# Eight-core vision tower: attention and expert stages issued in another order on every engine

## Chip, cores and metric

The kernel runs on one Trainium2 chip, on all 8 cores at once. Each core computes four of the 32 images by itself; no core waits for another. The time is that of the slowest core, in device microseconds (us). Lower is better.

## What is computed

Four post-norm blocks over (32 images, 37 tokens, 256 features), all in float32:

```python
h = tokens(x)                                   # 36 patches of 768 values @ W + b, a class token, positions
h = layernorm(h + attn0(h))                     # 16 heads of 16, causal softmax, output projection
h = layernorm(h + ffn0(h))                      # 8 experts of 256x256, top 2 per token, capacity C
h = layernorm(h + attn1(h))                     # 16 heads, 64 wide: q, k, v are 1024 wide, causal
h = layernorm(h + ffn1(h))                      # square(relu(xq @ Gq.T)) * (xq @ Uq.T), then @ Dq.T
# in ffn1 each row of x and of the hidden values is rounded to 8 bits by its own largest value,
# and each weight matrix to -1, 0, 1 times the mean of its absolute values
```

## The kernel before

**Tiling.** A core's four images are two pairs g = 0, 1. One pair is a 101-row tile: 37 tokens, a gap up to row 64, 37 tokens. The scores of attention are computed for two half sets of heads, b = 0, 1. PSUM has eight banks, and the table `FILLINGS` (line 73) lists in PE's order which product fills which bank. `claim` (line 303) takes the next entry, demands that it is the one asked for, and makes PE wait until the previous holder of the bank has been read out.

**Order of the work.** There is no planner. Each engine has one list of calls written out by hand, and runs it strictly in that order: PE from line 700, ACT from line 890, DVE from line 1214, POOL from line 1346, the DMA issues of SP from line 355. Engines meet only at semaphores. All input DMAs are issued by SP in one row in the first 19 us; 12 MB are moved.

**Calls that the change moves.**

- `project0` (420) multiplies for q and then k of the first attention. ACT's `keep_q0` (790) copies q out with one instruction; DVE's `keep_k0_of` (963) copies k out twice, one call for each half of the heads. `scores0` (455) waits for q and for both k copies. `masks` (447) writes the causal mask into the score banks first.
- `row_max` (974) takes the row maximum and subtracts it (DVE), `exponentials` (801) is ACT's. `p_flip` (478) transposes the probabilities by eight multiplications with the identity; each `keep_pt` copies half of them out, one on ACT (805), one on DVE (981). `values0` (432) makes v, copied half by `keep_v0` on ACT, half on DVE (968).
- `mix0(b, g)` (492) multiplies probabilities and values with 16 small multiplications a call. `normalise0` (995) on DVE divides and frees the result for `out0_flip` (511), whose copy feeds `out0` (522). `residual0(g)` (516) adds h in the same bank ahead of `out0`.
- `spread_flip` (567) and `combine` (587) bring the experts' results back to their tokens. `size_sum` (863, ACT) sums absolute weights; `sum_sizes` (692, PE) adds over partitions; `ternary_mean` and `ternary_inverse` (1191, 1196, DVE) make mean and inverse; `ternary_round` (870, ACT) and `ternary_keep` (1207, DVE) round. The banks of `sum_sizes` are freed only by `ternary_mean`.
- `norm1_front` (1104) and `norm1_back` (1108) are the second layer norm, with one POOL power in between (line 1322). `h2_flip` (595) transposes its output, after six filler multiplications (`keep_warm`, 397) where g = 0; ACT's `keep_h2t` (830) and DVE's `h2t_low` (1032) copy it. `values1(g, u)` (602) makes v with a weight split in two parts, u for a half of the columns; `project1(f)` (613) makes q and k in eight pieces, f = 0 waiting for `keep_h2t` of both pairs.
- `share_rows` (985, DVE) divides the second attention's probabilities before they are flipped. `mix1(b)` (625) mixes, `keep_o1t` (849, 1048) copies out on both engines, `residual1` (642) adds, `out1` (648) projects in two halves of the contraction.

Of the kernel before, what the change touches and what calls it, by code (L numbers as in the profile page):

```python
# [25 lines left out]
D = 256  # L26
# [44 lines left out]


FILLINGS = (
    ("tok", 0, 0), ("tok", 1, 1), ("q0", 0, 2), ("k0", 0, 3), ("s0", 0, 4, 5), ("s0", 1, 6, 7), ("v0", 0, 0),
    ("pt0", 0, 2, 3), ("y0", 0, 1), ("pt0", 1, 4, 5), ("y0", 1, 6), ("o0", 0, 7), ("o0", 1, 0), ("t0", 0, 2), ("t0", 1, 3),
    ("h1t", 0, 4), ("h1t", 1, 5), ("logit", 0, 7), ("logit", 1, 0), ("acc", 0, 2), ("acc", 1, 3), ("place", 0, 1),
# [7 lines left out]
    ("down", 0, 1), ("down", 1, 7))  # L84
# [4 lines left out]
def vit_tower(nc, consts, xw, qk0w, v0w, o0w, we, qk1w, v1w, o1w, wg, wu, wd, out):  # L89
    ctx = ExitStack()  # L90
    with ctx:
# [262 lines left out]
        @block.sync  # L354
        def _(sp):
            for i in range(len(CHUNKS)):
                c = slice(CHUNK_AT[i], CHUNK_AT[i + 1])
                sp.dma_start(xw_t[:, c, :], xw[:, c, :]).then_inc(w_in[f"xw{i}"], 16)  # L358
            sp.dma_start(cst[:, :], consts).then_inc(w_in["const"], 16)
            for i, kind in enumerate(("q0", "k0")):  # L360
                c = slice(i * D, (i + 1) * D)
                sp.dma_start(qk0w_t[:, :, c], qk0w[:, :, c]).then_inc(w_in[kind], 16)
            sp.dma_start(v0w_t, v0w).then_inc(w_in["v0"], 16)
            sp.dma_start(o0w_t, o0w).then_inc(w_in["o0"], 16)
            sp.dma_start(v1w_raw, v1w).then_inc(w_in["v1"], 16)
            for j in range(4):
                c = slice(1024 * j, 1024 * j + 1024)
                sp.dma_start(we_raw[:, c], we[:, c]).then_inc(w_in[f"we{j}"], 16)
            sp.dma_start(ff_raw[0][:, :], wg).then_inc(w_in["gate"], 16)
            sp.dma_start(qk1w_t[:, :, 0:W1], qk1w[:, :, 0:W1]).then_inc(w_in["qk1a"], 16)  # L370
            sp.dma_start(ff_raw[1][:, :], wu).then_inc(w_in["up"], 16)
            sp.dma_start(qk1w_t[:, :, W1:], qk1w[:, :, W1:]).then_inc(w_in["qk1b"], 16)
            sp.dma_start(ff_raw[2][:, :], wd).then_inc(w_in["down"], 16)
            sp.dma_start(o1w_raw, o1w).then_inc(w_in["o1"], 16)
            for g in range(PAIRS):
                sp.wait_ge(out_ready, g + 1)
                sp.dma_start(out[g], res[g][:, :]).then_inc(out_done, 16)
            sp.wait_ge(out_done, 16 * PAIRS)

        @block.tensor  # L380
        def _(pe):
# [15 lines left out]
            def keep_warm(n, bank):  # L397

                for _ in range(n):
                    mm(bank[:, :].rearrange("p (r n) -> p r n", r=4), ones_b[:, :], ones_b[:, :].unsqueeze(1).to_broadcast([128, 4, 128]))  # L400
# [19 lines left out]
            def project0(kind, at):  # L420
                ps = claim(pe, kind)
                pe.wait_ge(w_in[kind], 16)
                for k in range(KD):
                    pe.wait_ge(drained["tok"], k + 1)
                    for m in range(KD):

                        c = at + m * 128
                        last = mm(ps[:, m * T:(m + 1) * T].rearrange("p (i s) -> p i s", s=S), qk0w_t[:, k, c:c + 128],
                                  packed(h0t[:, k, :]), k == 0 and m == 0, k == KD - 1 and m == KD - 1)
                last.then_inc(full[kind], 1)  # L430
# [61 lines left out]
            def mix0(b, g):  # L492

                if b == 0:
                    claim(pe, "o0", g)
                ps = bank_of("o0", g)
                pe.wait_ge(drained["v0"], 2)
                pe.wait_ge(v0_ones, 3)
                pe.wait_ge(gaps_ready, 2)
                pe.wait_ge(pt_even[0], b + 1)  # L500
                pe.wait_ge(pt_odd[0], b + 1)
                w = 2 * (D0 + 1)
                for n in range(4 * b, 4 * b + 4):
                    j, t = n // 2, n % 2
                    for a in range(IMG):
                        i = IMG * g + a
                        last = mm(ps[side(a, SLOT), n * w:(n + 1) * w], pt[:, 4 * j + i, side(t, SLOT)], v0[0:GT, i, n, :])
                if b == 1:
                    last.then_inc(full["o0"], 1)

            def out0_flip(g):
                ps = claim(pe, "t0", g)
                pe.wait_ge(drained["o0"], g + 1)
                flip(ps, o0[g], KD).then_inc(full["t0"], 1)

            def residual0(g):

                ps = claim(pe, "y0", g)
                for k in range(KD):
                    mm(ps[0:GT, k * 128:(k + 1) * 128], h0t[:, k, tokens(g)], ident, k == 0, False)  # L520
# [66 lines left out]
            def combine(g):  # L587

                pe.wait_ge(drained["gt"], g + 1)
                pe.wait_ge(ys_ready[g], 1)  # L590
                for u in range(2):
                    last = mm(bank_of("acc", g)[0:GT, 0:D], spread_t[g][:, u, :], ys[g][:, u, :], False, u == 1)
                last.then_inc(full["acc"], 1)

            def h2_flip(g):
                ps = claim(pe, "h2t", g)
                if g == 0:
                    keep_warm(WARM_NORM, ps)
                pe.wait_ge(h2_ready, g + 1)
                flip(ps, h2[g], KD).then_inc(full["h2t"], 1)  # L600
# [91 lines left out]
            def sum_sizes(i):  # L692

                ps = claim(pe, "wsum", i)
                pe.wait_ge(ones_ready, 1)
                pe.wait_ge(wabs_ready, 2 * i + 2)
                for half in range(2):
                    last = mm(ps[:, 0:1], ones[:, :], wabs[:, 2 * i + half:2 * i + half + 1], half == 0, half == 1)
                last.then_inc(full["wsum"], 1)
# [2 lines left out]
            warm_up()  # L702
            embed()
            keep_warm(WARM_Q, banks[7])
            project0("q0", 0)
            project0("k0", D)
            pe.wait_ge(tables_ready, 6)
            masks(0, 0)
            masks(0, 1)
# [1 line left out]
            scores0(1)  # L711
            values0()
            p_flip(0, 0)
            residual0(0)
            p_flip(0, 1)
            residual0(1)
            mix0(0, 0)
            mix0(0, 1)
            mix0(1, 0)
            mix0(1, 1)  # L720
            out0_flip(0)
            out0_flip(1)
            out0(0)
            out0(1)
# [9 lines left out]
            experts(1)  # L734
            spread_flip(0)
            spread_flip(1)
            sum_sizes(0)
            combine(0)
            combine(1)
            h2_flip(0)  # L740
            values1(0, 0)
            values1(0, 1)
            h2_flip(1)
            for f in range(4):
                project1(f)
            masks(1, 0)
# [7 lines left out]
            values1(1, 0)  # L754
            values1(1, 1)
            mix1(0)
            residual1(0)
            residual1(1)
            p_flip(1, 1)
            sum_sizes(2)  # L760
            out1(0, 0, 4)
            out1(1, 0, 4)
# [23 lines left out]
        def _(act):  # L786
# [124 lines left out]
            keep_spread(1)  # L911
            size_sum(0, 1)
            size_sum(1, 0)
            ternary_round(0, 0)
            keep_h2t(0)
            ternary_round(0, 1)
            keep_v1(0, 0)
            keep_h2t(1)
            keep_v1(0, 1)
            keep_qk1(0)  # L920
            keep_qk1(1)
# [33 lines left out]
        def _(dve):  # L955
# [278 lines left out]
            dve.wait_ge(rest_ready, 6)  # L1234
            row_max(0, 0)
            row_max(0, 1)
            keep_v0(1)
            keep_pt(0, 0)
            keep_pt(0, 1)
            normalise0(0)  # L1240
            normalise0(1)
# [13 lines left out]
            v1w_low(0)  # L1255
            v1w_low(1)
            keep_ys()
            ternary_mean(0)
            ternary_inverse(0)
            norm1_front(0)  # L1260
            norm1_back(0)
            norm1_front(1)
            h2t_low(0)
            norm1_back(1)
            h2t_low(1)
            ternary_keep(0)
            row_max(1, 0)
            share_rows(0)
            ternary_mean(1)
            ternary_inverse(1)  # L1270
            row_max(1, 1)
            share_rows(1)
            keep_pt(1, 0)
            gu_sizes()
            keep_o1t(0)
            keep_pt(1, 1)
            ternary_mean(2)
            ternary_inverse(2)
            ternary_keep(1)
            ternary_keep(2)  # L1280
            keep_o1t(1)
            norm2_stats(0)
            norm2_centre(0)
            norm2_size(0)
# [167 lines left out]
```

## Time and profile before

| | us |
|---|---|
| time before, median of 3 runs | 108.13 (107.48 to 108.47) |
| the profiled execution, its own time | 108.42 |
| span of its slowest core (core 5) | 106.5 |
| spans of the eight cores | 102.4 to 106.5 |
| busy in core 5: PE / DVE / ACT / POOL | 83.6 / 53.8 / 39.5 / 12.4 |
| granted clock of TensorE, mean of a core | 0.938 to 0.972 |

The span runs from the first to the last instruction of a core. The time of the same execution is 1.9 us longer. A row of the profile names a line of the kernel, the engine, the operation, and `out<-in` by the program's names. Nearly all multiplications have line 383 (a helper), so groups are told apart by tiles; a transpose has line 393 or 488. Names with the same storage are shown by it: `space_w` is a first-layer weight or the second layer's v, `space_xw` is the second layer's q and k, `space_vo` the weight of its output projection. A granted clock of 1.00 is 2.4 GHz, 0.50 is 1.2 GHz.

### The profile page before, as it was taken

The numbers are of one execution on the slowest core, as the hardware profiler recorded it, in microseconds if no ns is written. First come the engines' busy times: TensorE is split into PE (matmuls) and PEld (weight loads), VectorE is DVE, ScalarE is ACT, GpSimd is POOL, SyncE is SP. The second block draws the span as 40 slices with busy tenths as digits, with TensorE's granted clock in tenths as the row PEclk, the third lists the DMA queues.
The fourth block names the chain that finished last, engine by engine and source line by source line (L and its number), as shares of the span: only waits on it lengthen the run. The fifth ranks groups of instructions, "written<-read, shape, count | busy, mean of one in ns | idle before, by whom it ended". The sixth has DMA issues, their size and how long they took to land.

```text
span 106.5 us, 2304 instructions; the slowest of 8 cores (102.4 to 106.5 us)
## 1 busy us (share of the span) xinstructions
PE 83.6 (79%) x937; PEld 63.2 (59%) x937; DVE 53.8 (50%) x144; ACT 39.5 (37%) x70; POOL 12.4 (12%) x37
## 2 busy tenths in 40 slices
PE   5969679897969495868899669949997996997800
PEld 5956369695636472725697567649765743444700
DVE  1000536933355693353342632653871188899951
ACT  5000010714114355926476635663711002794000
POOL 7900000000220000021000000000000046400040
PEclk9999999997699999999999999997559999999995
DMA  2989999999999985000000000000000000000002
GB/s 27 281 211 271 365 351 318 305 303 301 297 323 289 260 329 228 40 0 0 0 6 3 0 6 0 0 6 0 0 0 6 0 0 0 0 0 0 0 6 95
DMA packets 3690, 12.33 MB, mean 116 GB/s; under 512 B 352, under 2 KB 1504, under 8 KB 3040
## 3 DMA queue, kind: packets, MB, share of 16 engines
q1 hardware_dynamic: 3680, 12.19, 36.8%
q8 instruction: 7, 0.11, 0.5%
q14 instruction: 3, 0.02, 0.1%
HBM read 11.92 MB, written 0.26 MB: 114 GB/s over the span
## 4 chain that ended last, share of the span: by engine, by line
PE 46%; DVE 25%; DMA 8%; ACT 8%; issue 7%; SPq 2%; POOL 1%; POOLq 1%; DVEq 0%
PE psum L383 40%; DMA cst<-in_consts 8%; PE psum L488 3%; PE psum L393 3%; DVE hmax L1152 2%; DVE p L978 2%; DVE nmax L976 2%; ACT p L803 2%; DVE stats L1004 2%; SPq L358 2%; DVE psums L988 1%; DVE p L992 1%; ACT space_qk L881 1%; DVE space_vo L1148 1%; POOL rstd L1322 1%
## 5 line engine op out<-in xcount | busy, mean ns | idle before, releaser
L1322 POOL TENSOR_TENSOR rstd<-var_eps,mhalf 101x1 f32<-101x1 f32 x8 | 4.5, 559 | 83.0 <-DVE var_eps L1014 59.6
L383 PE MATMUL psum<-ones_b 128*128 128x512 bf16 x44 | 11.1, 379 | 0.0
L383 PE MATMUL psum<-h2t,space_qk 128*128 128x148 f32 x64 | 8.8, 292 | 2.3 <-DVE wmean L1194 1.7
L383 PE MATMUL psum<-space_vo,o1t 128*101 128x256 f32 x32 | 9.9, 478 | 0.6 <-DVE o1t L1050 0.6
L383 PEld LDWEIGHTS psum<-h2t,space_qk 128*128 128x128 f32 x64 | 8.2, 188 | 2.6 <-DVE wmean L1194 2.0
L383 PEld LDWEIGHTS psum<-space_vo,o1t 128*101 128x101 f32 x32 | 6.8, 218 | 3.1 <-DVE o1t L1050 0.7
L873 ACT ACTIVATE ff_raw<-ff_raw,magic_t,winv 128x1024 f32<-128x1024 f32 x6 | 7.3, 1235 | 0.7 <-DVE winv L1198 0.6
L383 PE MATMUL psum<-space_xw 64*37 64x37 f32 (+1 forms) x152 | 5.7, 216 | 1.8 <-DMA space_xw<-in_xw 1.2
L976 DVE TENSOR_REDUCE nmax<-psum 101x16 f32<-101x592 f32 x4 | 3.1, 772 | 7.8 <-PE psum L383 7.8
L383 PEld LDWEIGHTS psum<-ones_b 128*128 128x128 bf16 x44 | 4.3, 99 | 3.9
L383 PEld LDWEIGHTS psum<-space_xw 64*37 64x37 f32 (+1 forms) x152 | 4.6, 124 | 3.1 <-DMA space_xw<-in_xw 1.9
L867 ACT ACTIVATE wq<-ff_raw 128x1024 bf16<-128x1024 f32 x6 | 6.3, 1052 | 0.0
L1004 DVE BATCH_NORM_STATS2 stats<-psum 101x6 f32<-101x256 f32 x6 | 2.6, 429 | 5.6 <-PE psum L383 5.6
L803 ACT ACTIVATE p<-p 101x592 f32<-101x592 f32 x4 | 2.9, 713 | 6.1 <-DVE p L978 6.1
L1225 DVE TENSOR_SCALAR cst<-cst 128x36 f32<-128x36 f32 x2 | 0.5, 238 | 8.8 <-DMA cst<-in_consts 8.8
L383 PE MATMUL psum<-ones_b,few_ones 128*32 128x64 bf16 x72 | 3.9, 239 | 1.1 <-DVE ones_b L1215 1.1
L788 ACT ACTIVATE q<-psum 128x296 f32<-128x296 f32 x1 | 0.4, 417 | 11.7 <-PE psum L383 11.7
L788 ACT ACTIVATE space_xw<-psum 128x296 f32<-128x296 f32 x8 | 3.3, 413 | 3.8 <-PE psum L383 3.7
L383 PE MATMUL psum<-wq,xqt 128*101 128x512 bf16 x16 | 3.8, 380 | 1.1 <-DVE xqt L1143 1.0
L488 PE MATMUL psum<-cst,p 101*101 101x101 f32 x32 | 4.1, 279 | 0.5 <-ACT p L803 0.4
L383 PEld LDWEIGHTS psum<-ones_b,few_ones 128*32 128x32 bf16 x72 | 3.8, 130 | 1.1 <-DVE ones_b L1215 1.1
L383 PE MATMUL psum<-we_raw,xs 128*32 128x256 f32 x64 | 3.7, 380 | 0.8 <-issue 0.8
(163 smaller groups left out, 160.2 us busy)
## 6 DMA issues: line engine op xcount, KB each, us to landing
we_raw<-in_we SPq DMA_DIRECT2D x4, 512.0 KB, 13.1
space_qk<-in_qk1w SPq DMA_DIRECT2D x2, 1024.0 KB, 24.1
space_vo<-in_v1w SPq DMA_DIRECT2D x1, 1024.0 KB, 11.3
ff_raw<-in_wg SPq DMA_DIRECT2D x1, 1024.0 KB, 16.8
ff_raw<-in_wu SPq DMA_DIRECT2D x1, 1024.0 KB, 22.7
ff_raw<-in_wd SPq DMA_DIRECT2D x1, 1024.0 KB, 27.0
space_vo<-in_o1w SPq DMA_DIRECT2D x1, 1024.0 KB, 27.0
space_xw<-in_xw SPq DMA_DIRECT2D x2, 404.0 KB, 4.9
```

Source lines behind the costliest of these rows:

```text
L358: sp.dma_start(xw_t[:, c, :], xw[:, c, :]).then_inc(w_in[f"xw{i}"], 16)
L383: return nc.tensor.matmul(o, l, r, start=first, stop=last)
L393: last = nc.tensor.transpose(ps[0:size, i * step:i * step + GT], src[:, i * size:(i + 1) * size], (ident if id_ is None else id_)[0:GT, 0:GT])
L488: last = nc.tensor.transpose(banks[BANKS_OF[kind, b][m // 4]][0:GT, m % 4 * GT:(m % 4 + 1) * GT], pairs_of[:, m, 0:GT], ident[0:GT, 0:GT])
L788: return nc.scalar.activation(o, i, ACT.Copy, scale=scale)
L803: nc.scalar.activation(p[b][:, :, 0:S], p[b][:, :, 0:S], ACT.Exp).then_inc(p_exp[layer], 1)
L867: nc.scalar.activation(wq[:, i, c], ff_raw[i][:, c], ACT.Abs, accum_out=wabs[:, 2 * i + half:2 * i + half + 1]).then_inc(wabs_ready, 1)
L873: nc.scalar.activation(x, x, ACT.Identity, scale=winv[:, i:i + 1], bias=magic_t[:, :]).then_inc(wround, 1)
L976: nc.vector.tensor_reduce(nmax[b][:, :, :], half_banks(f"s{layer}", b), AX.X, ALU.max, negate=True).then_inc(nmax_ready[layer], 1)
L978: nc.vector.tensor_tensor(score_rows(b), half_banks(f"s{layer}", b), nmax[b][:, :, :].unsqueeze(3).to_broadcast([GT, 2, 8, S]), ALU.add).t ...
L1004: nc.vector.bn_stats(stats[g][:, i, :], src).then_inc(ln_stats[i], 1)
L1322: nc.gpsimd.tensor_tensor(rstd[g][:, i:i + 1], var_eps[g][:, i:i + 1], mhalf[0:GT, :], ALU.pow).then_inc(ln_rstd[i], 1)
```

## The change

The calls are put in another order on SP, PE, ACT and DVE, and the bank table follows. No instruction is added or removed, and none has another shape.

- k's weight DMA and k's projection go ahead of q's.
- Both `p_flip` of layer 0, then the four `mix0`, then `residual0(0)`, `out0_flip(0)`, `residual0(1)`, `out0_flip(1)`. On DVE `keep_pt(0, 0)` goes ahead of `keep_v0(1)`.
- `sum_sizes(0)` goes behind both `combine`. On DVE its mean and inverse go behind `norm1_front(1)`; on ACT the first `ternary_round` goes behind `keep_h2t(0)`, the second behind `keep_h2t(1)`.
- `h2_flip(1)` goes between the two halves of `values1(0, ...)`.
- On DVE `ternary_mean(1)` and `ternary_inverse(1)` go ahead of `share_rows(0)`, `keep_pt(1, 0)` ahead of `share_rows(1)`, `keep_o1t(1)` ahead of `ternary_keep(2)`. On PE `p_flip(1, 1)` goes ahead of both `residual1`.

```diff
--- before.py
+++ after.py
@@ -71,14 +71,14 @@
 
 
 FILLINGS = (
-    ("tok", 0, 0), ("tok", 1, 1), ("q0", 0, 2), ("k0", 0, 3), ("s0", 0, 4, 5), ("s0", 1, 6, 7), ("v0", 0, 0),
-    ("pt0", 0, 2, 3), ("y0", 0, 1), ("pt0", 1, 4, 5), ("y0", 1, 6), ("o0", 0, 7), ("o0", 1, 0), ("t0", 0, 2), ("t0", 1, 3),
+    ("tok", 0, 0), ("tok", 1, 1), ("k0", 0, 3), ("q0", 0, 2), ("s0", 0, 4, 5), ("s0", 1, 6, 7), ("v0", 0, 0),
+    ("pt0", 0, 2, 3), ("pt0", 1, 4, 5), ("o0", 0, 7), ("o0", 1, 0), ("y0", 0, 1), ("t0", 0, 2), ("y0", 1, 6), ("t0", 1, 3),
     ("h1t", 0, 4), ("h1t", 1, 5), ("logit", 0, 7), ("logit", 1, 0), ("acc", 0, 2), ("acc", 1, 3), ("place", 0, 1),
     ("xs", 0, 4, 5), ("ye", 0, 6), ("ye", 1, 7), ("gt", 0, 0), ("gt", 1, 1), ("wsum", 0, 4),
-    ("h2t", 0, 6), ("v1", 0, 7), ("v1", 1, 0), ("h2t", 1, 4),
-    ("qk1", 0, 5), ("qk1", 1, 1), ("qk1", 2, 2), ("qk1", 3, 3), ("s1", 0, 6, 7), ("wsum", 1, 0), ("qk1", 4, 4), ("qk1", 5, 5),
+    ("h2t", 0, 6), ("v1", 0, 7), ("h2t", 1, 5), ("v1", 1, 0),
+    ("qk1", 0, 4), ("qk1", 1, 1), ("qk1", 2, 2), ("qk1", 3, 3), ("s1", 0, 6, 7), ("wsum", 1, 0), ("qk1", 4, 5), ("qk1", 5, 4),
     ("qk1", 6, 0), ("qk1", 7, 1), ("s1", 1, 2, 3), ("pt1", 0, 6, 7), ("v1", 2, 4), ("v1", 3, 5), ("ot1", 0, 0, 1),
-    ("y1", 0, 6), ("y1", 1, 7), ("pt1", 1, 2, 3), ("wsum", 2, 4), ("ot1", 1, 4, 5),
+    ("pt1", 1, 2, 3), ("y1", 0, 6), ("y1", 1, 7), ("wsum", 2, 4), ("ot1", 1, 4, 5),
     ("xqt", 0, 0), ("gu", 0, 1), ("gu", 1, 2), ("gu", 2, 3), ("gu", 3, 4), ("xqt", 1, 5),
     ("gu", 4, 0), ("gu", 6, 7), ("gu", 5, 1), ("gu", 7, 2), ("hqt", 0, 3), ("hqt", 1, 4), ("hqt", 2, 5), ("hqt", 3, 0),
     ("down", 0, 1), ("down", 1, 7))
@@ -357,7 +357,7 @@
                 c = slice(CHUNK_AT[i], CHUNK_AT[i + 1])
                 sp.dma_start(xw_t[:, c, :], xw[:, c, :]).then_inc(w_in[f"xw{i}"], 16)
             sp.dma_start(cst[:, :], consts).then_inc(w_in["const"], 16)
-            for i, kind in enumerate(("q0", "k0")):
+            for i, kind in ((1, "k0"), (0, "q0")):
                 c = slice(i * D, (i + 1) * D)
                 sp.dma_start(qk0w_t[:, :, c], qk0w[:, :, c]).then_inc(w_in[kind], 16)
             sp.dma_start(v0w_t, v0w).then_inc(w_in["v0"], 16)
@@ -702,8 +702,8 @@
             warm_up()
             embed()
             keep_warm(WARM_Q, banks[7])
+            project0("k0", D)
             project0("q0", 0)
-            project0("k0", D)
             pe.wait_ge(tables_ready, 6)
             masks(0, 0)
             masks(0, 1)
@@ -711,14 +711,14 @@
             scores0(1)
             values0()
             p_flip(0, 0)
-            residual0(0)
             p_flip(0, 1)
-            residual0(1)
             mix0(0, 0)
             mix0(0, 1)
             mix0(1, 0)
             mix0(1, 1)
+            residual0(0)
             out0_flip(0)
+            residual0(1)
             out0_flip(1)
             out0(0)
             out0(1)
@@ -734,13 +734,13 @@
             experts(1)
             spread_flip(0)
             spread_flip(1)
-            sum_sizes(0)
             combine(0)
             combine(1)
+            sum_sizes(0)
             h2_flip(0)
             values1(0, 0)
+            h2_flip(1)
             values1(0, 1)
-            h2_flip(1)
             for f in range(4):
                 project1(f)
             masks(1, 0)
@@ -754,9 +754,9 @@
             values1(1, 0)
             values1(1, 1)
             mix1(0)
+            p_flip(1, 1)
             residual1(0)
             residual1(1)
-            p_flip(1, 1)
             sum_sizes(2)
             out1(0, 0, 4)
             out1(1, 0, 4)
@@ -911,11 +911,11 @@
             keep_spread(1)
             size_sum(0, 1)
             size_sum(1, 0)
+            keep_h2t(0)
             ternary_round(0, 0)
-            keep_h2t(0)
-            ternary_round(0, 1)
             keep_v1(0, 0)
             keep_h2t(1)
+            ternary_round(0, 1)
             keep_v1(0, 1)
             keep_qk1(0)
             keep_qk1(1)
@@ -1234,8 +1234,8 @@
             dve.wait_ge(rest_ready, 6)
             row_max(0, 0)
             row_max(0, 1)
+            keep_pt(0, 0)
             keep_v0(1)
-            keep_pt(0, 0)
             keep_pt(0, 1)
             normalise0(0)
             normalise0(1)
@@ -1255,30 +1255,30 @@
             v1w_low(0)
             v1w_low(1)
             keep_ys()
-            ternary_mean(0)
-            ternary_inverse(0)
             norm1_front(0)
             norm1_back(0)
             norm1_front(1)
+            ternary_mean(0)
+            ternary_inverse(0)
             h2t_low(0)
             norm1_back(1)
             h2t_low(1)
             ternary_keep(0)
             row_max(1, 0)
-            share_rows(0)
             ternary_mean(1)
             ternary_inverse(1)
+            share_rows(0)
             row_max(1, 1)
+            keep_pt(1, 0)
             share_rows(1)
-            keep_pt(1, 0)
             gu_sizes()
             keep_o1t(0)
             keep_pt(1, 1)
             ternary_mean(2)
             ternary_inverse(2)
             ternary_keep(1)
+            keep_o1t(1)
             ternary_keep(2)
-            keep_o1t(1)
             norm2_stats(0)
             norm2_centre(0)
             norm2_size(0)
```

## Rows read from the trace of the kernel before

**Rows 1.** Cores: span and mean granted clock of each core.
```profile
core 3: 105.6 us, clock 0.941
core 5: 106.5 us, clock 0.939
core 6: 102.7 us, clock 0.972
```

**Rows 2.** The page, core 5: granted clock in 40 slices of 2.66 us, tenths.
```profile
PEclk9999999997699999999999999997559999999995
```

**Rows 3.** Timeline of core 5, first attention: start, duration, engine, line, operation, count, [idle before].
```profile
12.56 2.26 PE L383 MATMUL psum<-h0t,space_w 128*128 128x148 f32 x16 [0.96 <-DVE h0t L960]
13.91 0.42 ACT L788 ACTIVATE q<-psum 128x296 f32<-128x296 f32 x1 [11.69 <-PE psum L383]
...
14.86 0.96 DVE L965 TENSOR_SCALAR k_of<-psum,cst 128x296 f32<-128x296 f32 x2 [2.23 <-PE psum L383]
...
15.96 1.07 PE L383 MATMUL psum<-k_of,q 32*37 32x74 f32 x64 [0.62 <-DVE k_of L965]
```

**Rows 4.** Timeline of core 5, probabilities to output projection.
```profile
21.55 0.60 PE L383 MATMUL psum<-cst,h0t 128*101 128x128 f32 x4
...
22.08 2.06 PE L383 MATMUL psum<-v,pt 101*64 101x34 f32 x64
...
24.58 0.36 PE L393 MATMUL psum<-cst,o 101*128 101x101 f32 x2 [0.44 <-DVE o L1000]
...
25.55 3.42 PE L383 MATMUL psum<-space_w,o0t 128*101 128x256 f32 x8
```

**Rows 5.** Timeline of core 5, experts' combination to second attention.
```profile
41.20 0.57 ACT L788 ACTIVATE spread_t<-psum 128x202 f32<-128x202 f32 x2 [1.43 <-PE psum L393]
...
42.95 0.58 PE L383 MATMUL psum<-wabs,ones 128*128 128x1 f32 x4 [1.61 <-ACT wq L867]
...
43.39 1.95 PE L383 MATMUL psum<-ys,spread_t 128*101 128x256 f32 x8
...
45.17 1.46 PE L383 MATMUL psum<-ones_b 128*128 128x512 bf16 x6
...
46.88 0.39 PE L393 MATMUL psum<-cst,h 101*128 101x101 f32 x2 [0.25 <-DVE h L1019]
...
52.12 4.29 PE L383 MATMUL psum<-h2t,space_qk 128*128 128x148 f32 x32 [0.52 <-ACT h2t L788]
```

**Rows 6.** Timeline of core 5, second attention: scores, mean of weights, flips, mix.
```profile
60.13 0.77 DVE L988 TENSOR_REDUCE psums<-p 101x16 f32<-101x592 f32 x1 [0.78 <-ACT p L803]
...
62.12 2.29 PE L383 MATMUL psum<-h2t,space_qk 128*128 128x148 f32 x16 [1.74 <-DVE wmean L1194]
...
68.12 0.77 DVE L988 TENSOR_REDUCE psums<-p 101x16 f32<-101x592 f32 x1 [0.78 <-ACT p L803]
...
70.74 1.16 PE L383 MATMUL psum<-pt,space_w 37*64 37x37 f32 x64 [1.34 <-DVE pt L983]
```

**Rows 7.** Timeline of core 6, the same mix to the third norm.
```profile
70.32 1.16 PE L383 MATMUL psum<-pt,space_w 37*64 37x37 f32 x64 [1.35 <-DVE pt L983]
...
77.81 0.69 DVE L1212 TENSOR_SCALAR wq<-wq 128x2048 bf16<-128x2048 bf16 x1
...
80.95 0.43 DVE L1004 BATCH_NORM_STATS2 stats<-psum 101x6 f32<-101x256 f32 x1 [2.06 <-PE psum L383]
```

**Rows 8.** Core 3's 31.7 to 41.0 us: stretch, length, busy by engine, PEclk, DMA share.
```profile
31.70:41.00 9.30, 7.96 (x61) 4.80 (x63) 5.21 (x16) 2.73 (x5) 0.00 (x0) 0.50 0.97 284
```

**Rows 9.** Timeline of core 2: output projection and mix of the second attention.
```profile
24.46 1.94 PE L383 MATMUL psum<-space_w,o0t 128*101 128x256 f32 x8
...
68.20 1.16 PE L383 MATMUL psum<-pt,space_w 37*64 37x37 f32 x64 [1.35 <-DVE pt L983]
```

**Rows 10.** Timeline of core 3: the same two.
```profile
25.26 1.94 PE L383 MATMUL psum<-space_w,o0t 128*101 128x256 f32 x8
...
73.18 1.16 PE L383 MATMUL psum<-pt,space_w 37*64 37x37 f32 x64 [1.35 <-DVE pt L983]
```

## Prediction

> **What bounds the kernel now.** I read the cores first: the slowest, core 5, spans 106.5 us, and others 102.4 to 105.6 with the same program [rows 1]. Then the chain of waits: PE holds 46% of it and DVE 25%, passing the work to each other, so an order can only win where one of them stands idle for the other. The DMA load ends near 42 us, and no DMA row stands in the chain after the embedding's. Then the timeline, stage by stage, for such idle times [rows 3 to 7], and last the granted clock [rows 2], because it explains the cores' differences. In core 5 it falls to 0.50 twice, near 25 and near 73 us.
>
> **What a fall of the clock costs.** Core 2 takes 1.94 us for the output projection at full clock, core 5 3.42 [rows 4, 9]. From the start of that projection to the mix of layer 1 core 2 needs 68.20 - 24.46 = 43.74 and core 5 70.74 - 25.55 = 45.19, so the first fall costs 1.45 [rows 4, 6, 9]. From that mix to the end core 5 needs 106.5 - 70.74 = 35.8 and core 6, which has no fall there, 102.7 - 70.32 = 32.4: the second fall costs 3.4 [rows 1, 6, 7]. Core 3 has neither. It falls once, later than the first place, in the router and expert stage: 0.50 all over 31.7 to 41.0 us [rows 8]. It needs 73.18 - 25.26 = 47.92 against core 2's 43.74, so this third place costs 4.2 [rows 9, 10]. Core 5 without falls would span 106.5 - 1.45 - 3.4 = 101.65.
>
> **The change, part by part.** No instruction is added, so every term is an idle time that goes.
>
> *Scores of layer 0.* Before, k is ready on PE at 14.84 and DVE's two copies (14.86 plus 0.96) are last; scores start at 15.96. With k first, the copies run beside q's products, at about 13.7 to 14.7. What is late next is q's copy: 14.86 plus 0.42, plus 0.14 to PE, gives 15.42. The masks, which end near 15.34, fit in. Gain 0.54 [rows 3]. The swap of the two weight DMAs, of equal size and next to each other in SP's list, is counted as nothing, since the projections swap too; if the second came late, the whole 0.54 would go. Bounds 0 to 0.96.
>
> *Mix of layer 0.* The four instructions of residual0(1) push the mix from about 21.65 to 22.08: they go behind it, gain 0.43 [rows 4]. residual0(0) filled a time in which PE waited for the exponentials. It now takes the 0.44 us in which PE waits for the division ahead of out0_flip(0), and residual0(1) the same wait ahead of out0_flip(1), where about 0.05 sticks out. The v copy behind keep_pt(0, 0) ends at about 21.5 old time plus 0.14; it just holds back no one. If it does, the cost is that copy, 0.6. Net 0.37. Bounds -0.2 to 0.45. First attention together: **0.91**.
>
> *Combination.* combine(0) waits behind the weight sizes, which wait for ACT's sum; it starts at 43.39. Its own last input is spread_t at 41.54 (two copies, the first half of 0.57 and its write), so it can start at 41.68: 1.71 earlier [rows 5]. The size products (0.58) and the six filler products (1.46) now stand between combine(1) and h2_flip(0). They end near 45.3, and h2 is ready at 46.88 - 1.71 = 45.17, so 0.15 is lost: the flip comes 1.56 earlier. Mean and inverse on DVE fall in POOL's and the flip's time; two short operations, 0.35, ahead of h2t_low(0) end as ACT's copies end. Both ACT roundings now stand behind copies; the first waits for the inverse anyway. If DVE were late here, up to 0.35 would go.
>
> *Second flip between the halves.* Before, flip, copy and handover (0.69) stood between the last value product and project1(0) at 52.12. Now the copy of pair 1 runs under the second half of values1(0, ...), 1.4 us long, behind ACT's copy of 0.60. The rounding that used to stand ahead of it is moved behind. Gain 0.65 [rows 5]. Bounds 0 to 0.69. Both together: **2.2**.
>
> *Mean of the weights ahead of share_rows(0).* PE stood 1.74 us for the bank that ternary_mean(1) frees, up to 62.12 [rows 6]. The mean and inverse need 0.35, and DVE is idle 0.78 just ahead of share_rows(0), so they are free there. PE goes on at 60.38; ACT's copy of qk1(6) starts when its weight sum ends at 61.86, still before the next is ready. Bounds 1.0 (ACT's copies late) to 1.74. I take **1.75** with the rounding, since scores follow as before.
>
> *keep_pt(1, 0) ahead of share_rows(1).* The copy takes 0.57, and DVE is idle 0.78 ahead of share_rows(1) for the exponentials. It moves into that hole. PE's idle 1.34 ahead of mix1(0) goes, for the value products end at 69.40 [rows 6]. p_flip(1, 1) needs share_rows(1), ready at 69.99 old time; mix1(0) lasts until 70.5 and hides that, by 0.5. Without that cover 0.6 would return. keep_o1t(1) ahead of ternary_keep(2) saves 0.12, the time by which the clip (77.81 plus 0.69) reached past the mix in core 6. The two clips, 1.95 us, then fill the 2.06 idle ahead of the third norm's statistics [rows 7], with 0.1 to spare: cost 0 to 0.4. Bounds of both 0.7 to 1.5, taken **1.45**.
>
> Sum at unchanged clock: 0.91 + 2.2 + 1.75 + 1.45 = **6.3 us**, between 2 and 6.6 by the bounds.
>
> **The clock.** Before its first fall PE did small-tile mix products and then waited twice around out0_flip. The residuals now fill both waits, and I take this fall as gone. Before the second fall PE idled 1.34, did small-tile products, and only then larger ones; the idle goes, and I take this fall as gone too. The router stage is not changed. Core 3 fell there, after it had no fall at the first place; the cores that now lose the first fall come into that stage as core 3 did. Slots there are narrow products between waits for DVE and POOL. So I expect that in most executions some core falls there and pays 4.2. A core like core 5 then spans 101.65 - 6.3 + 4.2 = 99.55. The eight cores start the output projection up to 1.27 apart (core 5 last), and which one falls is open, so I take off half of that: 98.9. The profiled execution is 108.42 - 106.5 = 1.9 longer than its span, and 0.3 above the median of the runs, which I leave aside. That gives **100.8 us**, chance 0.45; its own range is 98.5 to 102.
>
> **Rivals.**
>
> - *No fall at all* (0.30). For it speaks that six of eight cores got through the router stage; against it, that the first fall covers five of these. 101.65 - 6.3 + 1.9 = 97.3.
> - *The falls stay as they were* (0.08). The small-tile products are the same as before, and if those alone bring the clock down, both remain: 106.5 - 6.3 + 1.9 = 102.1.
> - *The clock falls earlier, at the flips* (0.07). Between values0 and the mix PE now does nothing but two times eight transposes and a wait; residual0, which stood beside them, is gone. If transposes carry little for the clock, it falls before the mix and lasts through the projection, like the second fall: 101.65 - 6.3 + 3.4 + 1.9 = 100.7. Rows show a full clock over this stretch before, with residual0 in it [rows 2]. The Trainium skill, "TensorE: Matmul & The Clock Gate", Part 4: PE-mode transpose, says that transposes do not count as work of the engine as other products do; by that this change takes away the stretch's only counted products.
> - *The idle times return elsewhere* (0.07), the change not doing what it says: the two large terms of the second attention meet a late copy of ACT. With half the gain, 106.5 - 3.15 - 4.85 + 4.2 + 1.9 = 104.6.
> - *Slower than before* (0.03): the clock, once down at the mix of layer 0, does not come back. Core 3 pays 4.2 for 9.3 us or somewhat more, about 0.42 per us at 0.50. To eat up the 11.15 us between 106.5 and 95.35 it must stay low for 26 us, from the mix to layer 1's projections; if it stays low for 35 us the time is 97.3 + 14.7 = 112. The wait for the POOL power and the router's narrow products speak for it, the filler products against it, which bring the clock back in every core.
>
> **How the numbers follow.** The first five cases lie between 97.3 and 104.6. 96.8 to 103.4 holds the first four with their errors and leaves out the last two. A measurement of this kernel can tell about 1% from no change, 107.05 to 109.2: the late-copy case reaches it only at its end, 0.02; slower 0.02; faster 0.96.
>
> **What would show it.** PE's idle before the score products of layer 0 with ACT's q copy as its end; combine ahead of the size products, starting 1.6 us after the experts' last product or less; no idle with wmean as its end in project1, and none with the DVE pt copy ahead of mix1(0). The granted clock: full at the layer-0 output projection and at the mix of layer 1, and in the slowest core 0.50 in the router stage. Full clock there in all cores would make it the 97.3 case. Idle of PE by h2t, space_xw or p in those places would prove my covers wrong, and a low clock ahead of mix0 the claim about residuals.

## The result and the profile after

The changed kernel takes 99.6 us (median, 97.05 to 101.48) against 108.76 for the kernel before in the same comparison; the ratio is 0.905, 95% interval 0.899 to 0.912. That ratio is taken from fast runs alone, of these six 97.05 and 97.54, so it is smaller than 99.6 over 108.76; the repeat below gives 0.929. The profiled execution took 97.54 us, its slowest core spans 95.6.

The cores of that execution, to be held against [rows 1]:

```profile
core 0: 93.4 us, clock 0.999
core 3: 95.6 us, clock 0.965
core 5: 95.4 us, clock 0.981
core 6: 92.9 us, clock 0.996
```

Core 0 ran at full clock all through its work. Core 5 before the change would have spanned 101.65 without its two falls.

The timeline of core 3 after the change, first attention, answering to [rows 3, 4]:

```profile
11.89 2.29 PE L383 MATMUL psum<-h0t,space_w 128*128 128x148 f32 x16 [0.30 <-DVE h0t L960]
...
13.21 0.96 DVE L965 TENSOR_SCALAR k_of<-psum,cst 128x296 f32<-128x296 f32 x2 [1.31 <-PE psum L383]
...
14.28 0.42 ACT L788 ACTIVATE q<-psum 128x296 f32<-128x296 f32 x1 [12.06 <-PE psum L383]
14.75 0.91 PEld L383 LDWEIGHTS psum<-k_of,q 32*37 32x37 f32 x64 [0.34 <-ACT q L788]
14.76 1.08 PE L383 MATMUL psum<-k_of,q 32*37 32x74 f32 x64
...
20.46 2.14 PE L383 MATMUL psum<-v,pt 101*64 101x34 f32 x64
...
22.53 0.68 PE L383 MATMUL psum<-cst,h0t 128*101 128x128 f32 x4
...
23.05 0.35 PE L393 MATMUL psum<-cst,o 101*128 101x101 f32 x2
...
23.92 1.94 PE L383 MATMUL psum<-space_w,o0t 128*101 128x256 f32 x8
```

k's two copies now run beside q's products, the weight load of the scores waits for ACT's q copy, and the residual stands where PE waited for DVE's division. The output projection runs at full clock, 1.94 us.

The same core, combination to mix of layer 1, answering to [rows 5, 6]:

```profile
40.19 1.97 PE L383 MATMUL psum<-ys,spread_t 128*101 128x256 f32 x8 [0.26 <-ACT spread_t L788]
...
41.99 0.50 PE L383 MATMUL psum<-wabs,ones 128*128 128x1 f32 x4
42.36 1.46 PE L383 MATMUL psum<-ones_b 128*128 128x512 bf16 x6
43.70 0.39 PE L393 MATMUL psum<-cst,h 101*128 101x101 f32 x2
...
48.26 4.21 PE L383 MATMUL psum<-h2t,space_qk 128*128 128x148 f32 x32
...
54.17 4.29 PE L383 MATMUL psum<-h2t,space_qk 128*128 128x148 f32 x32
...
55.32 0.15 DVE L1194 TENSOR_SCALAR wmean<-psum 128x1 f32<-128x1 f32 x1
...
61.31 0.57 DVE L983 COPY pt<-psum 101x404 f32<-101x404 f32 x1
...
63.38 1.16 PE L383 MATMUL psum<-pt,space_w 37*64 37x37 f32 x64
```

combine now ends its wait with spread_t, not with the weight sum. Pieces 4 to 7 of project1 run as one block of 32 at 54.17, where before two blocks of 16 stood apart (58.11 and 62.12 in core 5). The wmean row, at 55.32, stands behind the subtraction of the row maximum and ahead of `share_rows(0)`, and the mix has no idle time ahead of it. What is left of the clock shows in two stretches of core 3: full in the first attention, half at the experts.

```profile
17.00:20.50 3.50, 2.59 (x32) 2.14 (x29) 2.92 (x5) 2.29 (x4) 0.00 (x0) 1.00 0.99 302
...
34.50:37.70 3.20, 3.20 (x38) 1.99 (x32) 2.56 (x3) 0.62 (x3) 0.00 (x0) 0.50 1.08 301
```

Start to start, the stages have the same length in every core within 0.1 us where the clock is full, so they can be compared (before core 5 or the named core, after core 3):

| stage | before | after | gain |
|---|---|---|---|
| first projection to scores | 15.96 - 12.56 = 3.40 | 14.76 - 11.89 = 2.87 | 0.53 |
| scores to output projection | 9.59 | 9.16 | 0.43 |
| combine to h2_flip | 3.49 | 3.51 | -0.02 |
| experts' end to combine | 2.55 | 0.75 | 1.80 |
| first value product to project1(0) | 3.69 | 3.01 | 0.68 |
| project1(0) to the second score products | 12.79 | 10.71 | 2.08 |
| those to mix1(0) | 5.83 | 4.41 | 1.42 |
| mix1(0) to the second out1 (before: core 6) | 8.62 | 8.48 | 0.14 |

Together 7.06 us at unchanged clock.

### The profile page after: what moved, and what is told of

It is laid out like the page before. It is cut to its first block, busy times and chain, and to the rows that moved or that the text cites. A ratio compares the mean times of both kernels' runs of the same rounds, so it can differ in the third digit from the quotient of the medians.

```text
span 95.6 us, 2304 instructions; the slowest of 8 cores (92.9 to 95.6 us)
## 1 busy us (share of the span) xinstructions
PE 80.4 (84%) x937; PEld 61.9 (65%) x937; DVE 53.5 (56%) x144; ACT 39.1 (41%) x70; POOL 12.4 (13%) x37
## 4 chain that ended last, share of the span: by engine, by line
PE 52%; DVE 22%; DMA 8%; issue 6%; ACT 5%; SPq 2%; POOL 1%; POOLq 1%; DVEq 0%; ACTq 0%
PE psum L383 47%; DMA cst<-in_consts 8%; PE psum L488 3%; DVE hmax L1152 3%; DVE stats L1004 2%; PE psum L393 2%; SPq L358 2%; DVE p L978 2%; DVE nmax L976 2%; ACT space_qk L881 1%; DVE var_eps L1014 1%; DVE mv L1007 1%; POOL rstd L1322 1%; DVE space_vo L1148 1%; ACT space_qk L877 1%
## 5 line engine op out<-in xcount | busy, mean ns | idle before, releaser
L383 PE MATMUL psum<-space_vo,o1t 128*101 128x256 f32 x32 | 7.4, 383 | 0.6 <-DVE o1t L1050 0.6
L383 PE MATMUL psum<-space_xw 64*37 64x37 f32 (+1 forms) x152 | 6.3, 224 | 1.0 <-DMA space_xw<-in_xw 0.5
L383 PEld LDWEIGHTS psum<-space_xw 64*37 64x37 f32 (+1 forms) x152 | 5.5, 131 | 2.1 <-ACT space_xw L788 1.1
L383 PEld LDWEIGHTS psum<-space_vo,o1t 128*101 128x101 f32 x32 | 5.2, 167 | 2.1 <-DVE o1t L1050 0.7
L383 PE MATMUL psum<-we_raw,xs 128*32 128x256 f32 x64 | 5.3, 506 | 0.8 <-issue 0.8
L383 PEld LDWEIGHTS psum<-we_raw,xs 128*32 128x32 f32 x64 | 3.3, 142 | 2.5 <-issue 2.0
L383 PE MATMUL psum<-v1w_hi,h2t_hi 128*101 128x512 f32 x8 | 3.3, 415 | 1.2 <-DVE h2t_lo L1035 1.2
```

The costliest lines, as they stand in the source:

```text
L383: return nc.tensor.matmul(o, l, r, start=first, stop=last)
```

## The experiments

The first four each put one part back into the changed kernel, in one or two executions each (medians 100.12, 99.66, 102.65 and 100.48 us). They are read from their stages, since the falls of the clock make single times spread by more than the parts are worth. The others have five to eight executions each.

**q first again** (SP, PE and the table).

```diff
-            project0("k0", D)
             project0("q0", 0)
+            project0("k0", D)
```

> The changed kernel with q's weights and projection ahead of k's again. Theory (k first lets DVE's two copies run beside q's products): from the first product of the projections to the first score product 3.40 us in every core as before the change, against 2.87 in the changed kernel; everything behind shifts by 0.5. Rival (the order of the two weight DMAs gave it, or the time comes from elsewhere): 2.87 stays, or a DMA ends a wait of PE between the two projections.

Measured: 3.34 to 3.44 in the eight cores, against 2.77 to 2.88 in the changed kernel. Timeline of its core 1:

```profile
13.21 0.42 ACT L788 ACTIVATE q<-psum 128x296 f32<-128x296 f32 x1 [10.99 <-PE psum L383]
14.16 0.96 DVE L965 TENSOR_SCALAR k_of<-psum,cst 128x296 f32<-128x296 f32 x2 [2.40 <-PE psum L383]
...
15.27 0.95 PE L383 MATMUL psum<-k_of,q 32*37 32x74 f32 x57 [0.62 <-DVE k_of L965]
```

DVE's two copies, 0.96 against ACT's 0.42, are last again and PE waits for them: the theory holds, with 0.57 in the mean of the eight cores. What the DMA swap alone does was not tried.

**Residuals back behind the flips** (PE and table).

```diff
             p_flip(0, 0)
+            residual0(0)
             p_flip(0, 1)
+            residual0(1)
             mix0(0, 0)
...
-            residual0(0)
             out0_flip(0)
-            residual0(1)
             out0_flip(1)
```

> The changed kernel with residual0(0) and residual0(1) each behind their flip again, on PE only. Theory: from the first score product to the first product of the output projection 9.5 us at full clock, against 9.1 in the changed kernel, and the granted clock falls at that projection again in some cores (five of eight before the change, none in the changed kernel's profile), which makes its 8 products 3.4 us instead of 1.94 there. Rival (the fall was the phase of that execution, not the residuals' place): no fall there in any core. Rival by a rule on transposes: the changed kernel would have fallen ahead of the mix and this one not.

Measured: 9.50 to 9.58 from scores to projection, 0.42 more than in the changed kernel, and the projection at half clock in cores 2 and 3. Core 3:

```profile
20.98 2.06 PE L383 MATMUL psum<-v,pt 101*64 101x34 f32 x64
23.49 0.36 PE L393 MATMUL psum<-cst,o 101*128 101x101 f32 x2 [0.44 <-DVE o L1000]
24.11 0.36 PE L393 MATMUL psum<-cst,o 101*128 101x101 f32 x2 [0.26 <-DVE o L1000]
24.38 3.63 PE L383 MATMUL psum<-space_w,o0t 128*101 128x256 f32 x8
```

The bare waits are back, and 1.94 has become 3.63. Two cores of one execution are few; the filled kernel below repeats it.

**Sizes ahead of combine again** (PE).

```diff
+            sum_sizes(0)
             combine(0)
             combine(1)
-            sum_sizes(0)
```

> The changed kernel with sum_sizes(0) ahead of both combine again, on PE only. Theory: combine starts behind ACT's weight sum again, and from the experts' last product to the first value product it takes 7.6 us as before, against 5.8 in the changed kernel. Rival (ACT and DVE, reordered, are what made it early): less than 6.3.

Measured: experts' end to first value product 7.60 in seven cores (8.80 in one at half clock), against 5.82. Core 1:

```profile
37.40 0.57 PE L393 MATMUL psum<-cst,spread 101*128 101x101 f32 x4
39.57 0.58 PE L383 MATMUL psum<-wabs,ones 128*128 128x1 f32 x4 [1.61 <-ACT wq L867]
40.01 1.95 PE L383 MATMUL psum<-ys,spread_t 128*101 128x256 f32 x8
```

With PE's order alone put back, the whole 1.78 is gone. Whether PE's new order would gain it without the moves on DVE and ACT was not tried. Core 4, the one with 8.80, had its granted clock at 0.50 once more from 43.7 to 47.0 us, at the second layer norm's flips.

**Mean behind share_rows(0) again** (DVE).

```diff
-            ternary_mean(1)
-            ternary_inverse(1)
             share_rows(0)
+            ternary_mean(1)
+            ternary_inverse(1)
```

> The changed kernel with ternary_mean(1) and its inverse behind share_rows(0) again, on DVE only. Theory: PE waits for wmean ahead of project1(6); from project1(0) to the second score products 12.7 us, against 10.7 in the changed kernel, that is 2.0 and not only the 1.74 of idle time. Rival (the other moves made PE's bank free anyway): 10.7 to 11.2.

Measured: 12.72, 2.00 more in every core. Core 0:

```profile
51.68 2.26 PE L383 MATMUL psum<-h2t,space_qk 128*128 128x148 f32 x16
55.69 2.29 PE L383 MATMUL psum<-h2t,space_qk 128*128 128x148 f32 x16 [1.74 <-DVE wmean L1194]
```

From the first to the 17th of the 32 products it is 55.69 - 51.68 = 4.01 here and 2.10 in the changed kernel, 1.91 more; the last one starts 2.00 later. The row's idle time of 1.74 is counted from the modelled end of the first 16 products, 2.26 after their start, and so is less than the price. What makes up the difference of 0.26 was not taken apart.

**The changed kernel again**, with the next two in one comparison.

> The changed kernel itself again, beside the two below. Theory: 0.90 to 0.92 of the kernel before; executions spread by some per cent, since the slowest core has in some a short fall of the granted clock in the router stage (about 1.5 us), in others a longer one (about 4 us). Rival (nothing but the order counts): all executions within 0.5%.

Measured: 100.15 us (99.95 to 101.19), ratio 0.929, 0.924 to 0.934, above the expected 0.90 to 0.92. In the profiled execution three cores fell for long. Core 5, 24.0 to 30.4 and 30.5 to 40.7 us, with the granted clock behind the five engines:

```profile
24.00:30.40 6.40, 5.31 (x34) 3.67 (x34) 3.38 (x16) 1.96 (x4) 1.10 (x2) 1.00 1.01 283
30.50:40.70 10.20, 8.86 (x71) 5.14 (x72) 5.00 (x14) 3.27 (x6) 0.00 (x0) 0.50 0.91 345
```

From the output projection to the experts' end these cores need 18.02 us against 13.83 in cores at full clock: 4.19. In the profile after, the same stage took 15.13 to 15.51 in five cores: 1.3 to 1.7. The three cores that fell for long have a mean granted clock of 0.933 to 0.934; by that sign, 0.930 to 0.935, such a core was in all six executions here and in three of the six above. The rival, all executions within 0.5%, is out: 99.95 to 101.19.

**keep_pt(1, 0) behind share_rows(1)** (DVE).

```diff
-            keep_pt(1, 0)
             share_rows(1)
+            keep_pt(1, 0)
```

> The changed kernel with DVE's keep_pt(1, 0) behind share_rows(1) again. Theory: PE stands idle 1.3 us ahead of mix1(0) again, 1.4 from the second scores to the mix, and the granted clock falls at mix1 or just behind in some cores, which costs 3.4 there: 1.4 us longer in executions where the slowest core does not fall, up to 4.8 where it does; ratio to the kernel before 0.92 to 0.95. Rival (the fall there has nothing to do with that idle time): 1.4 us, ratio 0.91 to 0.93, and full clock at the first out1 in all cores.

Measured: 100.99 us (100.28 to 108.15), ratio 0.934, 0.930 to 0.938; 5.83 from scores to mix in all cores, 1.42 more. The ratio lies in the range of the theory, but the clock was full at out1 in all cores of the profile, as the rival has it. Core 1:

```profile
62.52 1.16 PE L383 MATMUL psum<-pt,space_w 37*64 37x37 f32 x64 [1.35 <-DVE pt L983]
...
65.64 3.68 PE L383 MATMUL psum<-space_vo,o1t 128*101 128x256 f32 x16
```

So the price of the idle time is shown, and this idle time alone, with p_flip(1, 1) still ahead of both residual1, did not bring the clock down in any of eight cores. One of the eight executions took 108.15, with a mean granted clock of 0.80 to 0.83 in cores 4 to 7; why is open.

**Fillers in the router stage** (PE).

```diff
-                if g == 0:
-                    keep_warm(WARM_NORM, ps)
+                keep_warm(WARM_NORM if g == 0 else 2, ps)
...
+                keep_warm(2, ps)
                 pe.wait_ge(drained["place"], 1)
...
                 if g == 0:
+                    keep_warm(3, ps)
                     pe.wait_ge(drained["xs"], 2)
```

> The changed kernel with filler products (keep_warm, results unused) in the waits of the router stage: two ahead of the second h1 flip, two ahead of dispatch, three ahead of the experts; each is 0.215 us at full clock and stands in an idle time of 0.5 to 0.8. Theory (the falls there come from the waits): full clock in the router stage in all cores and executions, time 0.875 to 0.89 of the kernel before, spread below 1%. Rival (narrow router products bring the clock down whatever stands beside them, or the fillers are themselves late): ratio as e0_after or up to 0.5 us worse.

Measured: **96.77 us** (96.50 to 96.95), ratio 0.896, 0.893 to 0.899, where the changed kernel beside it had 0.929. It beats both kernels, though the ratio lies a little above the expected 0.875 to 0.89. Core 5 over the same stretches as above:

```profile
24.00:30.40 6.40, 5.84 (x37) 3.80 (x36) 2.98 (x13) 2.25 (x5) 1.10 (x2) 1.00 1.01 288
30.50:40.70 10.20, 9.91 (x111) 6.10 (x109) 6.73 (x21) 5.59 (x11) 0.00 (x0) 1.00 0.90 340
```

The column to read is the granted clock: 0.50 has become 1.00, and the projection-to-experts stage takes 13.63 to 13.70 in all cores. With the router quiet, the two other places could be tested. The four runs that follow were timed in one comparison without the filled kernel, and the kernel before took 109.11 us in it (107.36 to 110.58), against 108.11 beside the filled one, so differences of less than 1% from its 96.77 us or 0.896 are unsure.

**Filled, with the second attention's order as before.**

```diff
-            keep_pt(1, 0)
             share_rows(1)
+            keep_pt(1, 0)
...
-            p_flip(1, 1)
             residual1(0)
             residual1(1)
+            p_flip(1, 1)
```

> The filled kernel (e6_fillers), with keep_pt(1, 0) behind share_rows(1) on DVE and both residual1 ahead of p_flip(1, 1) on PE, as before the change: the idle time of 1.3 us ahead of mix1(0) is back, and the router stage can no longer fall. e6_fillers took 96.8 us. Theory (that idle time with the mix behind it brings the clock down in some core of most executions): 1.4 for the idle time and up to 3.4 for the fall, 100 to 102 us in most executions, and 0.50 in some core between the mix and the first out1. Rival (no link): 98.2 us in all executions.

Measured: 100.44 us (99.53 to 101.54), ratio 0.929, 0.919 to 0.939. In cores 2 and 5 mix1(0) to the second out1 takes 11.83, against 8.50 in the six others: the fall costs 3.33. Core 5:

```profile
62.21 1.16 PE L383 MATMUL psum<-pt,space_w 37*64 37x37 f32 x64 [1.35 <-DVE pt L984]
...
64.25 1.56 PE L488 MATMUL psum<-cst,p 101*101 101x101 f32 x8
...
66.36 6.00 PE L383 MATMUL psum<-space_vo,o1t 128*101 128x256 f32 x16
```

The 16 products of out1 take 6.00 here and 3.68 at full clock. The idle time and the fall come back together: five of the six executions have cores at a mean clock of 0.944 to 0.952, as cores 2 and 5 have here (0.952 and 0.950). But this run puts back two edits at once. keep_pt(1, 0) behind share_rows(1) alone, above, brought the same idle time of 1.35 and no fall, so the order of residual1 and p_flip(1, 1) may be a part of the cause or all of it; residual1 ahead of the flip alone was not tried.

**Filled, with the residuals back.** The edit is that of the second experiment.

> The filled kernel with residual0(0) and residual0(1) each behind their flip again: the two waits around out0_flip are bare. Theory (they bring the clock down at the output projection in some core of most executions): 0.4 for the order and 1.45 for the fall, 98.0 to 98.9 us, against 96.8. Rival (order only): 97.2 us in all executions.

Measured: 97.76 us (96.95 to 98.60), ratio 0.904, 0.897 to 0.911; 9.51 to 9.52 to the projection, and core 3 at half clock behind it:

```profile
24.17 3.60 PE L383 MATMUL psum<-space_w,o0t 128*101 128x256 f32 x8
```

Its stage took 15.27 us against 13.65. The median lies between the two expectations, 97.2 and 98.0 to 98.9, since not every execution pays. With the same fall in two cores of the second experiment and none there in the ten profiles that have the residuals behind the mix, the residuals' place is what decides here.

**Fillers ahead of dispatch and experts only.**

> The changed kernel with fillers only ahead of dispatch (2) and the experts (3), not ahead of the second h1 flip. Theory: the fall near 34 us, at the experts, goes; the one near 30 us, behind the h1 flips, remains in some cores, but is over after a short stretch since the next products are dense: 97.5 to 98.7 us. Rival (the later fillers carry it all): 96.8 as with all fillers.

Measured: 97.85 us (96.47 to 99.60), ratio 0.903, 0.894 to 0.912. Four cores fall behind the h1 flips, for 1.5 to 1.7 each, none at the experts. Core 5, 30.5 to 33.8 and 33.9 to 42.0 us:

```profile
30.50:33.80 3.30, 3.30 (x12) 1.53 (x10) 1.37 (x11) 1.15 (x2) 0.00 (x0) 0.50 0.92 351
33.90:42.00 8.10, 7.84 (x96) 4.96 (x96) 5.11 (x10) 4.33 (x9) 0.00 (x0) 1.00 0.73 295
```

None of the six executions has a core at a mean clock below 0.959, where the long falls gave 0.93. So with the late fillers a fall that has begun stays short, and none comes at the experts; with the two products between the h1 flips the early one is gone too.

**Filled, sizes behind h2_flip(0)** (PE, DVE, table).

```diff
-            sum_sizes(0)
             h2_flip(0)
+            sum_sizes(0)
...
-            ternary_mean(0)
-            ternary_inverse(0)
             h2t_low(0)
+            ternary_mean(0)
+            ternary_inverse(0)
```

> The filled kernel with sum_sizes(0) behind h2_flip(0) on PE, where PE waits 1.1 us for the copies, and its mean and inverse behind h2t_low(0) on DVE. Theory: h2_flip(0) no longer stands behind the size products; from the experts' last product to the first value product 5.7 us against 5.95, and 96.5 us in all. Rival (DVE or ACT late by the moved mean): 5.9 or more, or a wait of PE ahead of project1.

Measured: 97.22 us (96.45 to 97.75), ratio 0.901, 0.894 to 0.908. Experts' end to first value product takes 5.82 against 5.93 to 5.96, half of the gain that was expected, and the stage behind it gives 0.06 back (3.02 against 2.95 to 2.98). But core 2 fell at the second layer norm's flips, 43.7 to 47.0 us, where core 4 of **Sizes ahead of combine again** fell too:

```profile
43.70:47.00 3.30, 3.30 (x11) 2.27 (x10) 0.34 (x1) 2.00 (x5) 0.00 (x0) 0.50 0.00 0
```

It paid 0.3 and 1.5 us in two stages for that. No gain over the filled kernel is shown.

## Why the prediction held, and where it was off

Forecast 100.8, measured 99.6, inside the stated range, and the course of things was as said: the idle times went, the first two falls went, the router's stayed. Two terms were mis-sized, both towards too long a time.

- *Scores of layer 0*: 0.54 predicted, 0.53 measured in the table's cores and 0.57 in the mean of eight, with q's copy last, as said. *Residuals*: 0.37 against 0.42; the v copy behind keep_pt held no one back.
- *Combination*: 1.56 against 1.78. combine came 1.80 earlier, not 1.71, and the 0.15 that the filler products were to cost did not show: combine to flip took 3.51 against 3.49. *Second flip*: 0.65 against 0.68.
- *Mean ahead of share_rows(0)*: 1.75 against 2.00, and above its upper bound of 1.74. This is the largest size error of the sum: the working took the idle time of the row as the price of the wait, and from start to start it costs 0.26 more.
- *keep_pt(1, 0) and keep_o1t(1)*: 1.45 against 1.56. Behind the clips 0.20 of DVE's idle time was left ahead of the statistics of the third norm, not 0.1.
- The sum, 6.3, was 7.06, above the 6.6 given as its upper bound. That bound was added up too low: the parts' own upper ends, with 1.71 for the combination, give 7.05.
- *First and second fall gone*: right for the output projection and for the mix of layer 1 in both profiles of the changed kernel; experiments put both back, at 1.6 and 3.33 against prices of 1.45 and 3.4. For the first the reason is shown too, the residuals' place. For the second it is not: "the idle goes, and I take this fall as gone too", but the idle time put back by itself brought no fall in any core of its profile, and only together with the old order of residual1 and p_flip(1, 1) did it come back. That step was right in its outcome, and its cause stays open.
- *The router stage* fell, as forecast, and in the repeat at the price, 4.19. "In most executions" holds as well: nine of twelve show such a core by the mean clock. But in the profile after the falls were short and cost 1.3 to 1.7, so a single price of 4.2 was too high for part of the executions.
- With 7.06 in place of 6.3 the forecast becomes 100.0, against 100.15 in the repeat, where every execution had a long fall. What is left of the 1.2 in the first comparison is its three executions without one. The case without any fall, 97.3, becomes 96.5: the filled kernel, whose profile has no fall there, takes 96.50 to 96.95.
- *The rival by the rule on transposes* did not come. Between the value products and the mix PE now has only the two times eight flips, and core 3's granted clock there is 1.00 (17.0 to 20.5 us above); the nine other profiles with that order show no fall there either. The rival rests on the Trainium skill ("TensorE: Matmul & The Clock Gate", Part 4: PE-mode transpose), which says that transposes do not count as busy time of the engine in the way other products do. The fall that the rival made of this did not come, and nothing in these traces bears the rule out; but the stretch is 2.4 us long (18.09 to 20.46 in core 3), and a run that changes the flips alone was not made.

## What to carry to other kernels

Where engines work in hand-written order, look in the timeline for the wait whose last input is not what the instruction itself needs but what stands ahead of it in the list (a small sum, a mean that frees a bank, a copy behind a longer chain), and move the short one into the hole just before the long one. Price such a wait on PE from start to start, not by the idle time of the row. Then look at the granted clock of every core: here waits of 0.24 to 0.76 us between narrow products were followed by stretches at half clock that cost 1.3 to 4.2 us, and seven unused products placed there were worth 3.4 us, more than any single wait removed. And when a fall has two possible causes, put them back one at a time.

## What the runs showed of the hardware

- No wait of PE ahead of the falls looked at here was longer than 1.4 us, and the largest price, 4.19, followed waits of 0.24 to 0.55 us between narrow products in the router stage. Seven filler products there, 0.215 us each (six such products take 1.46 in the rows and four 1.03), took 3.4 us from the time and the spread from 1.2 to 0.45 us.
- The same kernel falls in different cores from one execution to the next, in one core for a third of the price of another: 1.3 to 1.7, 3.4 in single cores that fell twice shortly (17.18 and 17.19 us for the stage in **q first again** and three others), or 4.2. A profile of one execution doesn't tell the typical case: the one after the change, 97.54, was the second shortest of its six.
- In the filled kernel's profile the last stretch of the span, the write of the output behind the last norm, took 3.3 us in core 3 and 2.1 in core 2, with the same work before it; this was not followed up.
